# A hybrid layer (selective scan, FFN, block attention, FFN): another chunking, another layout of the scan's operands, and another way for the weights of the first chunk

### What is the reference?

```python
x = L0_attn_a_x                                    # (8, 2048, 1024)
x = x + mamba(layernorm(x), ...)                   # itself returns its input + out
x = x + ffn(layernorm(x), ...)
x = x + attention(layernorm(x), ...)
x = x + ffn(layernorm(x), ...)

def mamba(x, ...):
    xn = (x - mu) * lax.rsqrt(var + EPS) * gamma + beta
    xz = jnp.einsum('bld,ed->ble', xn, W_in) + b_in          # 1024 -> 4096
    xin, z = (xz[..., :ED], xz[..., ED:])                    # ED = 2048
    xc = _silu(depthwise causal convolution of xin, 15 taps, + conv_b)
    xdbl = jnp.einsum('ble,re->blr', xc, W_x)                # 2048 -> 96
    dt_low, Bm, Cm = 64, 16 and 16 columns of xdbl
    delta = jax.nn.softplus(jnp.einsum('blr,er->ble', dt_low, W_dt) + b_dt)
    A = -jnp.exp(A_log)                                      # (2048, 16)
    def step(h, inp):                                        # one token
        dA = jnp.exp(d_t[..., None] * A)
        dBx = d_t[..., None] * B_t[:, None, :] * x_t[..., None]
        h = h * dA + dBx                                     # state (ED, 16)
        y = jnp.sum(h * C_t[:, None, :], axis=-1)
    y = (y + xc * D_param) * _silu(z)
    return x + jnp.einsum('ble,de->bld', y, W_out) + b_out

def ffn(x, ...):        # 1024 -> 4096 -> 1024, exact GELU, plus low-rank terms m1, m2
    h = x @ W1.T + scale * (x with m1) + b1                  # m1, m2 from tokens 1 to 16
    return gelu(h) @ W2.T + scale * (h with m2) + b2

def attention(x, ...):  # 16 heads of 64, full attention within blocks of 64 tokens
    q, k, v = x @ Wq + bq, x @ Wk + bk, x @ Wv + bv
    softmax(q k^T / sqrt(D)) v, block by block
```

### Which lines change?

- The chunks are 384, 384, 384, 384, 384 and 128 tokens.
- Chunk 0's input-projection and convolution weights are cast in a few large DMAs into buffers that later hold other things (the weight ring of P, xnP, XR, hT, the ring fw), and stored to DRAM as bf16 from there. Chunk 0's convolution output stays in hT and isn't read back.
- The weights of P are converted from float32 DRAM to bf16 DRAM by DMAs of their own, four in flight; P then always loads the bf16 copy.
- A partition of the scan holds one channel, and the 8 segments are 8 states. `delta` is read where it was made: `rep` and DXR are gone. B and C are broadcast to all 128 partitions (16 rows each). TensorE sums the 16 states with an identity of 128 columns.
- The convolution's input is no longer written to DRAM: the shifted copies are taken from xh in SBUF. The 16 tokens ahead of a chunk are projected again (400 columns in place of 384).
- The rings are 3 deep for xh, x4 and the convolution weights, 6 for fw, and x projections run two ahead. The planner's constants and the size of the buffer for DMA descriptors differ.

```diff
...
-NFW = 4
+NFW = 6
+NCW = 3
+NK = 4
+NX = 3
+LX = 2
...
-    nc = bass.Bass("TRN2", target_bir_lowering=False)
+    nc = bass.Bass("TRN2", target_bir_lowering=False, dynamic_dma_scratch_size=4096)
...
-    fxn = sb("fxn", [128, 8, TM], BF16)
+    fxn = sb("fxn", [128, 8, TM + 16], BF16)
+    fh = sb("fh", [128, 8, 16], BF16)
     fw = sb("fw", [128, NFW, 1024], BF16)
-    cw = sb("cw_sb", [128, 2, 512], BF16)
-    xh = sb("xh", [128, 2, TM], BF16)
-    x4 = sb("x4", [128, 2, 4, TM + 12], BF16)
+    cw = sb("cw_sb", [128, NCW, 512], BF16)
+    xh = sb("xh", [128, NX, TM + 16], BF16)
+    x4 = sb("x4", [128, NX, 4, TM + 12], BF16)
...
-    DXR = sb("DXR", [128, 3, 2, 3 * TM // 2], F32)
     dA = sb("dA", [128, 2, 8 * (TM + 2)], F32)
     U = sb("U", [128, 3, 8 * (TM + 2)], BF16)
-    bcB = sb("bcB_sb", [128, 4, TM], BF16)
-    bcC = sb("bcC_sb", [128, 4, TM], BF16)
+    bcB = sb("bcB_sb", [128, 16, TM], BF16)
+    bcC = sb("bcC_sb", [128, 16, TM], BF16)
...
+    wkeep = [("o", m) for m in range(8)] + [("1a", m) for m in range(16)] + [("2a", m) for m in range(16)]
+    wkeep += [("q", m) for m in range(8)] + [("v", m) for m in range(4)]
...
+    XG = [("fs0", 0, 1), ("fs1", 1, 2), ("fd0", 2, 4), ("fd1", 4, 6), ("fd2", 6, 8), ("fd3", 8, 10), ("ft0", 10, 13),
+          ("ft1", 13, 16)]
+    ZG = [("za0", 0, 1), ("zb0", 1, 3), ("zc0", 3, 6), ("zc1", 6, 9), ("ze0", 9, 13), ("zc2", 13, 16)]
+    CG = [("ca0", 0, 1), ("cb0", 1, 4), ("cb1", 4, 8), ("cb2", 8, 12), ("cb3", 12, 16)]
...
+    def wx0(a, b):
+
+        if b <= 10:
+            return wp.rearrange("p a b -> p (a b)")[:, a * 1024:b * 1024]
+        if b <= 13:
+            return xnP.rearrange("p a b -> p (a b)")[:, (a - 10) * 1024:(b - 10) * 1024]
+        return fw.rearrange("p a b -> p (a b)")[:, (a - 10) * 1024:(b - 10) * 1024]
+
+    def wz0(a, b):
+
+        if b <= 3:
+            return fw.rearrange("p a b -> p (a b)")[:, a * 1024:b * 1024]
+        if b <= 13:
+            return wp.rearrange("p a b -> p (a b)")[:, (a - 3) * 1024:(b - 3) * 1024]
+        return xnP.rearrange("p a b -> p (a b)")[:, (a - 13) * 1024:(b - 13) * 1024]
+
+    def wc0(a, b):
+
+        if b <= 12:
+            return XR.rearrange("p a b -> p (a b)").bitcast(BF16)[:, 512 * a:512 * b]
+        return hT[:, 16 * chunks[0] + 512 * (a - 12):16 * chunks[0] + 512 * (b - 12)]
...
             def x4_load(c):
-                sl = c % 2
+                n = 16 * k + c
+                sl = n % NX
                 sy.wait_ge(*sv("xe", k, c))
-                sy.dma_start(out=d_xin[c, :, 16 + t0:16 + t0 + T], in_=xh[:, sl, 0:T]).then_inc(*at("xst%d" % sl, k, c, by=16))
-                yield k, 0.06
-                if c >= 2:
-                    sy.wait_ge(*sv("fm", k, "c", c - 2))
-                elif k >= 1:
-                    sy.wait_ge(*sv("fm", k - 1, "c", c + 14))
-                sy.wait_ge(*sv("xst%d" % sl, k, c))
+                if n >= NX:
+                    sy.wait_ge(*sv("fm", (n - NX) // 16, "c", (n - NX) % 16))
                 for s in range(4):
+                    a = xh[32 * s:32 * s + 32, sl, 1:T + 13]
                     sy.dma_start(out=x4[:, sl, s, 0:T + 12],
-                                 in_=bass.AP(d_xin.tensor, (c * 128 + 32 * s) * XP + 1 + t0, [[XP, 32], [1, 4], [1, T + 12]])
-                                 ).then_inc(*at("x4%d" % sl, k, c, by=16))
+                                 in_=bass.AP(a.tensor, a.offset, [a.ap[0], [1, 4], [1, T + 12]])
+                                 ).then_inc(*at("xq%d" % sl, n, by=16))
...
-        def rep(g):
-            k, c, T = kc(g)
-            sy.wait_ge(*sv("dx", g))
-            for h in range(2):
-                p = 2 * g + h
-                if p >= 3:
-                    sy.wait_ge(*sv("da", p - 3))
-                    sy.wait_ge(*sv("bx", p - 3))
-                for i in range(2):
-                    s = 2 * h + i
-                    sy.dma_start(out=DXR[:, p % 3, i, 0:3 * T // 2],
-                                 in_=DX[32 * s:32 * s + 32, g % 2, 0:3 * T // 2].rearrange("p (o t) -> p o t", o=1).to_broadcast((32, 4, 3 * T // 2))
-                                 ).then_inc(*at("rp%d" % (p % 3), p, by=16))
-
-        def bc_load(k, which):
+        def bc_load(k, which, h):
             T, t0 = chunks[k], T0[k]
-            dst, name = (bcB, "bcB") if which == 0 else (bcC, "bcC")
-            if which == 0:
+            dst, name = (bcB, "bcB%d" % h) if which == 0 else (bcC, "bcC%d" % h)
+            if which == 0 and h == 0:
                 sy.wait_ge(*sv("rows", k))
             if k >= 1:
-                sy.wait_ge(*sv("bx" if which == 0 else "cg", 32 * k - 1))
-            for j in range(4):
-                sy.dma_start(out=dst[:, j, 0:T],
-                             in_=bass.AP(d_rows.tensor, (16 * which + 4 * j) * LT + t0, [[0, 32], [LT, 4], [1, T]])
-                             ).then_inc(*at(name, k, by=16))
+                sy.wait_ge(*sv("bx" if which == 0 else "cg", 32 * k - 2 + h))
+            sy.dma_start(out=dst[:, 8 * h:8 * h + 8, 0:T],
+                         in_=bass.AP(d_rows.tensor, (16 * which + 8 * h) * LT + t0, [[0, 128], [LT, 8], [1, T]])
+                         ).then_inc(*at(name, k, by=16))
...
+        def cast_x(name, a, b):
+            gp.dma_start(out=wx0(a, b).rearrange("p (c t) -> p c t", t=1024),
+                         in_=h_win[a:b, :, :].rearrange("c p t -> p c t")).then_inc(*at(name, by=16))
+
+        def cast_conv(name, a, b):
+            gp.dma_start(out=wc0(a, b).rearrange("p (c t) -> p c t", t=512),
+                         in_=h_cw[a:b, :, :].rearrange("c p t -> p c t")).then_inc(*at(name, by=16))
+
+        def cast_z(name, a, b):
+            if a >= 3:
+                gp.wait_ge(*sv("wx"))
+                gp.wait_ge(*sv("fm", 0, "x", 9 if b <= 13 else 12))
+            gp.dma_start(out=wz0(a, b).rearrange("p (c t) -> p c t", t=1024),
+                         in_=h_win[16 + a:16 + b, :, :].rearrange("c p t -> p c t")).then_inc(*at(name, by=16))
+
+        for x, c in ((0, 0), (1, None), (2, 1), (3, 2), (4, None), (5, 3), (6, 4), (7, None)):
+            cast_x(*XG[x])
+            yield 0, 0.6
+            if c is not None:
+                cast_conv(*CG[c])
                 yield 0, 0.6
-            if i < 16:
-                cast_conv(i)
-                yield 0, 0.6
-            if i >= 2:
-                keep(i - 2)
-                yield 0, 0.6
-            if 1 <= i <= 16:
-                keep_conv(i - 1)
-                yield 0, 0.6
+        for n, a, b in ZG[:2]:
+            cast_z(n, a, b)
+            yield 0, 0.6
+        for n, a, b in XG:
+            gp.wait_ge(*sv(n))
+        for a, b in ((0, 10), (10, 13), (13, 16)):
+            gp.dma_start(out=d_win[a:b, :, :].rearrange("c p t -> p c t"),
+                         in_=wx0(a, b).rearrange("p (c t) -> p c t", t=1024)).then_inc(*at("wx", by=16))
+        yield 0, 2.4
+        for n, a, b in ZG[2:]:
+            cast_z(n, a, b)
+            yield 0, 0.6
+        for n, a, b in CG:
+            gp.wait_ge(*sv(n))
+        for a, b in ((0, 12), (12, 16)):
+            gp.dma_start(out=d_cw[a:b, :, :].rearrange("c p t -> p c t"),
+                         in_=wc0(a, b).rearrange("p (c t) -> p c t", t=512)).then_inc(*at("cx", by=16))
+        yield 0, 1.2
+        for n, a, b in ZG:
+            gp.wait_ge(*sv(n))
+        for a, b in ((0, 3), (3, 13), (13, 16)):
+            gp.dma_start(out=d_win[16 + a:16 + b, :, :].rearrange("c p t -> p c t"),
+                         in_=wz0(a, b).rearrange("p (c t) -> p c t", t=1024)).then_inc(*at("wz", by=16))
+        yield 0, 1.8
...
+    def gpsimd_S(gp):
+        for i, (kind, m) in enumerate(wkeep):
+            if i >= NK:
+                gp.wait_ge(*sv("wk%d" % (i % NK), i - NK))
+            gp.dma_start(out=psrc(kind, m, d_wp, d_qv), in_=psrc(kind, m, h_wp, h_qv)).then_inc(*at("wk%d" % (i % NK), i, by=16))
+            yield 0, 0.6
+
     def gpsimd_P(gp):
-        def new(i):
-            return plist[i][0] == 0 and plist[i][1] not in ("1b", "2b")
-
-        def keep(i):
-
-            k, kind, m = plist[i]
-            gp.wait_ge(*sv("wc%d" % (i % NW), i))
-            gp.dma_start(out=psrc(kind, m, d_wp, d_qv), in_=wp[:, i % NW, :]).then_inc(*at("wt%d" % (i % NW), i, by=16))
-
         for i, (k, kind, m) in enumerate(plist):
             sl = i % NW
             if i >= NW:
                 gp.wait_ge(*sv(*prel(i - NW)))
-                if new(i - NW):
-                    gp.wait_ge(*sv("wt%d" % sl, i - NW))
-            if new(i):
-                gp.dma_start(out=wp[:, sl, :], in_=psrc(kind, m, h_wp, h_qv)).then_inc(*at("wc%d" % sl, i, by=16))
             else:
-                if k <= 1:
-                    a = pidx[(0, kind.replace("b", "a"), m)]
-                    gp.wait_ge(*sv("wt%d" % (a % NW), a))
```

(123 more changed lines are left out.)

271 lines of the change are left out of this document (133 added, 138 removed), and 11 rows, old and new, of the table SEMS.

### What did one profiled run look like?

The page is one execution under the profiler, slowest core; times in us unless marked ns, Lnnn a source line. Parts: engine busy times, 40 slices in busy tenths (PEclk is TensorE's granted clock), DMA queues, the critical chain, the costliest instruction groups (busy, mean ns, idle before and its releaser), DMA issues.

```text
span 3122.2 us, 53791 instructions; the slowest of 8 cores (3085.3 to 3122.2 us)
## 1 busy us (share of the span) xinstructions
PE 2056.7 (66%) x18464; PEld 1410.4 (45%) x18464; DVE 2151.4 (69%) x1818; ACT 1738.2 (56%) x2950; POOL 481.6 (15%) x904
## 2 busy tenths in 40 slices
PE   1333554465543678976878977868868678667868
PEld 0222222243332554643554644645644556435757
DVE  2007898668678588898788888888889788870020
ACT  1116775566444557676648577558668466550222
POOL 2221110111210111111111111111111111101211
PEclk9996776777876888997889989979979889878979
DMA  7756675979993687765688766777766756535545
GB/s 133 151 135 179 186 201 144 223 190 237 244 251 120 198 292 211 240 200 170 171 262 222 223 195 198 216 216 214 221 183 205 228 163 189 154 98 193 193 159 196
DMA packets 339085, 609.06 MB, mean 195 GB/s; under 512 B 42730, under 2 KB 209066, under 8 KB 338818
## 3 DMA queue, kind: packets, MB, share of 16 engines
q0 software_dynamic: 107312, 365.62, 40.1%
q1 hardware_dynamic: 231508, 240.01, 28.7%
HBM read 462.13 MB, written 80.97 MB: 174 GB/s over the span
## 4 chain that ended last, share of the span: by engine, by line
PE 41%; DMA 22%; ACT 15%; issue 8%; SPq 7%; DVE 6%; ACTq 0%; DVEq 0%; POOLq 0%
PE PB L1410 17%; PE PB L1457 10%; ACT dA L1141 7%; DMA d_xin<-xh 6%; PE FB L1301 5%; DMA x<-d_xin 4%; SPq L386 3%; DMA XS<-d_xs 3%; PE PB L1494 2%; DVE U L808 2%; DMA hT<-d_yg 2%; ACT L1141 2%; PE FB L1320 1%; SPq L462 1%; DMA d_xs<-xs 1%
## 5 line engine op out<-in xcount | busy, mean ns | idle before, releaser
L808 DVE TENSOR_TENSOR_SCAN U<-dA,U 128x3088 bf16<-128x3088 f32 (+1 forms) x192 | 1128.0, 5875 | 100.2 <-ACT dA L1141 99.8
L1141 ACT ACTIVATE dA<-DXR,Aq 128x384 f32<-128x384 f32 (+1 forms) x1536 | 742.2, 567 | 160.9 <-DVE U L808 81.8
L1410 PE MATMUL PB<-wp_sb,hT 128*128 128x256 bf16 x5120 | 609.1, 278 | 105.3 <-DMA hT<-d_yg 68.0
L1410 PEld LDWEIGHTS PB<-wp_sb,hT 128*128 128x128 bf16 x5120 | 509.9, 100 | 185.0 <-issue 115.1
L1457 PE MATMUL PB<-xnP,wp_sb 128*128 128x384 bf16 (+1 forms) x3072 | 543.0, 325 | 61.2 <-ACT hT L1229 60.9
L1301 PE MATMUL FB<-fxn,fw 128*128 128x384 bf16 (+1 forms) x1536 | 336.4, 379 | 154.6 <-ACT xs L1096 100.3
L655 POOL DMA_DIRECT2D wp_sb<-d_wp x392 | 207.2, 529 | 1406.8 <-PE PB L1457 744.5
L1457 PEld LDWEIGHTS PB<-xnP,wp_sb 128*128 128x128 bf16 x3072 | 313.2, 103 | 239.1 <-issue 102.7
L792 DVE TENSOR_TENSOR U<-DXR,bcB_sb 128x3072 bf16<-128x3072 bf16 (+1 forms) x192 | 302.1, 1576 | 160.0 <-DMA DXR<-DX 146.7
L1301 PEld LDWEIGHTS FB<-fxn,fw 128*128 128x128 bf16 x1536 | 167.6, 116 | 299.3 <-issue 243.9
L824 DVE TENSOR_TENSOR U<-U,bcC_sb 128x3072 bf16<-128x3072 bf16 (+1 forms) x192 | 302.3, 1574 | 0.3
(11 more groups left out here) (123 smaller groups left out, 2205.5 us busy)
## 6 DMA issues: line engine op xcount, KB each, us to landing
wp_sb<-d_wp POOLq DMA_DIRECT2D x392, 512.0 KB, 5.0
DXR<-DX SPq DMA_DIRECT2D x256, 288.0 KB, 6.2
fw<-d_win POOLq DMA_DIRECT2D x160, 256.0 KB, 4.5
wp_sb<-d_qv POOLq DMA_DIRECT2D x60, 512.0 KB, 5.4
x<-d_xin SPq DMA_DIRECT2D x256, 99.0 KB, 3.7
DXR<-DX SPq DMA_DIRECT2D x128, 192.0 KB, 4.3
wp_sb<-wp POOLq DMA_DIRECT2D x40, 512.0 KB, 14.2
d_wp<-wp_sb POOLq DMA_DIRECT2D x40, 512.0 KB, 13.2
```

The lines of the kernel that those rows point to most:

```text
L808: ve.tensor_tensor_scan(out=u, data0=dA[:, p % 2, 0:8 * (T + 2)], data1=u, initial=0.0, op0=ALU.mult, op1=ALU.add).then_inc(*at("scan", p))
L1141: a = ac.activation(out=seg(dA, p % 2, T)[:, 4 * h + j, 2:T + 2], in_=DXR[:, p % 3, h, 0:T], func=AF.Exp, scale=Aq[:, col:col + 1])
L1410: m = te.matmul(out=PB[:, b, q2 * 256:(q2 + 1) * 256], lhsT=lhs(pc * 8 + kk, j), rhs=w[:, kk * 256:(kk + 1) * 256], start=(pc == 0 and kk ...
```

### How fast was the old version?

| | us |
|---|---|
| median of 3 runs | 3146.64 |
| lowest, highest | 3127.3, 3203.66 |
| profiled execution, its own time | 3123.76 |
| its span, slowest core (core 5) | 3122.2 |
| TensorE matmul busy | 2056.7 (66%) |
| VectorE busy | 2151.4 (69%) |
| ScalarE busy | 1738.2 (56%) |
| GpSimd busy | 481.6 (15%) |
| DMA moved | 609.06 MB, mean 195 GB/s |

### What was expected?

VectorE was taken to bound the middle, with TensorE's added work holding chunks at 455 us. 130 + 5 x 455 + 580 = 2985 us profiled; with the median's 23 us offset and something for collisions, 3020 us, range 2910 to 3125.

### What happened to the run time?

Slower: a run takes 3.9% more time than it did.

The changed kernel took 3258.85 us, the median of 4 runs, against 3136.97 for the kernel before. The ratio is 1.039, with a 95% interval of 1.0333 to 1.0447: slower by 3.9%, where 4% faster was forecast. Ratios leave out the executions in which one die ran at a lower granted clock, and where only a fastest run is given, no interval could be drawn. The profiled execution took 3263.24 us, and its slowest core, core 2, spans 3261.7.

What follows compares the result with a forecast made beforehand.

Steps and rivals of the forecast that it cites:

- what sets the stages: Middle of the kernel: VectorE, 417 us busy of 500, is nearest to full, ahead of TensorE at 395.
- its shorter waits: VectorE in the middle: the DXR wait (129 us over 1900) disappears, taking 2 of 5 us of idleness from each full unit.
- 455 us a full chunk: Each of five full chunks of 384 tokens takes 455 us, against 471 before and 440 if VectorE alone set it.
- The bill on TensorE: State sum: 18 full matmuls take 3.4 us, about 2 us more a unit, some 30 us a chunk.
- The start: Before the first scan: direct copies, three slots and weights cast ahead bring it from 240 us to 130.
- The end: After the scan of chunk 4: P of 384 tokens and P of 128 tokens follow, 580 us.
- The two passes: P at the end: about 380 us for 384 tokens and about 200 us for 128 tokens.
- the forecast sum for a profiled execution: Whole kernel: start, five full chunks and end, 130 + 5 x 455 + 580 = 2985 us.

### Why was the prediction wrong?

**The main cause.** The stream of each chunk that runs after the scan (output projection, FFN, attention, FFN) can start only when chunk 0's scan is done, and hardly pauses from there to the end of the kernel: before the change and after it, it takes up a chunk 6 to 24 us after storing the one ahead. It started at 561 us before and at 737 us after, and took 2561 us from there to the end before and 2525 after: 176 - 36 = 140 us, the whole of the difference between the profiled cores. Two causes of the later start are shown, each in one kernel. One is that chunk 0 has 384 tokens in place of 256. In the kernel before with the new chunk sizes and nothing else of the change, the stream started at 698 us and the kernel was 3.0% slower (ratio 1.030); with the constants of the planner, which fixes the order of the steps, refitted to these sizes it started at 701 us and the kernel was 1.1% slower (1.003 to 1.019). The other is the traffic of the weight conversions, DRAM to DRAM, in the changed kernel: with 48 of the 52 conversions left out the stream started at 675 us and the ratio fell from 1.039 to 1.014.

Cut at the scans, the kernel before took 240 us to the first scan, 296 for chunk 0's scan, 1934 for the four full chunks and 652 from chunk 5's first scan to the end, 3122 in all; the changed kernel took 240, 468, 1902 and 652, 3262 in all. So the 172 us more for chunk 0 were met by 32 us fewer in the middle, and by nothing at either end.

Putting the old sizes back into the changed kernel did not cure it. In the order of the change it was then 7% slower than the kernel before (one execution) and not 3.9%; without the 48 conversions its ratio was 1.021 against 1.014, and only in another order was it 18 us faster than with the new sizes (3278 and 3296 us). So the share of the sizes is shown in the kernel before, and in the changed kernel it stays open.

**The step that failed: what sets the stages.** The prediction took VectorE for the pacemaker of the middle, since it is the busiest (417 us of 500), booked its shorter waits as time, and charged 455 us a full chunk. But in the changed kernel VectorE is ahead of the stream behind the scan. Chunk 5's first scan began there at 2610 us, and the post-scan stream took up chunk 4 only at 2703, 12 us after it had begun to store chunk 3; in the kernel before it took it up 22 us after the scan. And with equal sizes VectorE's waits did not get shorter in sum (331 and 334 us over the four stages below): those that disappeared were paid again at other places. The waits of VectorE from chunk 1's first scan to chunk 5's, in the kernel before with the new sizes (682 to 2579 us) and in the changed kernel (708 to 2610):

```profile
DVE U L808 <- ACT dA L1141: 86.4, 24, 10.2
DVE U L792 <- DMA DXR<-DX: 71.3, 15, 14.2
DVE DX L779 <- DMA XS<-d_xs: 52.1, 13, 9.0
DVE XR L959 <- PE PB L1417: 37.0, 25, 6.2
```

```profile
DVE U L849 <- ACT dA L1183: 128.2, 35, 25.5
DVE XR L998 <- PE PB L1479: 72.4, 28, 14.4
DVE DX L819 <- DMA XS<-d_xs: 29.9, 6, 12.1
DVE U L866 <- DMA bcC_sb<-d_rows: 26.7, 4, 10.1
```

The copy to four partitions (DXR) no longer appears, and in its place the waits for dA (the scan's factors, which ScalarE makes) and for TensorE's results grew by 77 us. These four stages took 1897 us in the first kernel and 1902 in the second, with VectorE busy for 1566 and 1568 us: with equal sizes the new layout of the scan brought nothing here. The five full chunks took 2371 us (240 to 2610), 474 each, 96 us more in all.

**The bill on TensorE was right, its weight was not.** About 2 us a unit was forecast; it is 3.05 - 0.91 = 2.1. But with 12 of the 16 matmuls of the state sum left out, 203 us of busy time, the ratio fell by only one point (1.039 to 1.029), some 30 us over six chunks, where the forecast had put 15 us on every full chunk. The Trainium skill says under "TensorEngine Tiling (Array Packing)", Key Properties, that different tiles of the array can load weights and multiply in parallel. The trace agrees: 16 matmuls in four column groups took 0.91 us of busy time a unit, and 16 over the full width take 3.05.

**The start was mis-sized by 110 us.** The trip of the convolution's input through DRAM went, and its wait with it in part: TensorE still waited 61 us for the shifted copies, where it was 80. But the first scan stayed at 240 us in place of the 130 forecast. Part of that is the larger chunk 0: in the kernel before with 384 tokens first, the first scan came at 264 us, so the new start won 24 us for its size. Two waits grew. VectorE stood 51.5 us for the first loads of x, up to 31.7 for one (21.1 before), and TensorE 90 us for the layer norm (60 before, and 66 there with 384 tokens). And the copies landed after 8.0 us in the median (99 KB), where the smaller ones of before (67 KB) took 4.2 from 66 to 190 us. The forecast had counted a shorter path and the same queues; the change filled the queues at the same time (DMA share 0.87 over the first 240 us, 0.68 before). With the conversions begun later the first scan came at 219 us; with 48 of them gone at 218. So they are 20 us of the miss, and the wait for the first loads of x stayed with them gone (52 us). What else is at the start, the large casts above all, was not tried by itself, so the rest stays open.

The Trainium skill, "DMA: Bandwidth & Descriptors", section Queues, rings and completion order, says that each DMA engine goes round between the queues it has work for, a whole packet at a time. A small transfer on SyncE's queue thus has to share with GpSimd's bulk. The trace agrees: stores of 192 KB landed in 7.6 us beside the conversions and in 2.0 without them.

**The end was mis-sized by 72 us.** The two passes themselves came as forecast: 363 us for 384 tokens (380 forecast), 189 us for 128 (200 forecast). What was missing from the sum is the lag: 93 us between chunk 5's first scan (2610) and the take-up of chunk 4 (2703). And halving the last chunk saved only 48 us (237 to 189). TensorE's busy time fell by 72 us there, but it now waited 29 us for weights, which are all loaded again for the smaller chunk, and not at all for them in the last pass of before; the DMA share is 0.70, at 230 GB/s, where it was 0.56 and 184.

**The three misses make the whole.** 110 + 96 + 72 = 278 us, and the forecast sum for a profiled execution was 2985: 2985 + 278 = 3263.

**What stays open.** From the storing of chunk 0 to that of chunk 3 the post-scan stream took 1444 us in the changed kernel, 1370 in the kernel before with the same sizes, and 1343 in the kernel before. Neither the state sum (1435 with a quarter of it) nor the conversions (1445 without 48 of them) explain these 74 us. The order can move this stretch: in the kernel before with the new sizes, refitting it brought 1358 down to 1305 us in the median of the eight cores, where the changed kernel has 1435. Where TensorE had less to do, it waited more: over this stretch it was busy for 1135 us and idle for 308 in the changed kernel, and busy for 1072 and idle for 363 with a quarter of the state sum. And how the planner's fixed order shares in the changed kernel's time is not settled: one other order made it slower (5.5% over the kernel before), while with the old sizes another order was worth 91 us to it.

### What carries over to other kernels?

Where several streams share the engines, look for the one that hardly ever pauses, by comparing when a stage's input was ready with when it was taken up (here 2610 and 2703 us); the busiest engine need not be the pacemaker (VectorE was 85% busy, 397 us of 467, and ahead). If such a stream starts only behind the first chunk, 128 tokens more in that chunk can start it much later (137 us in the kernel before), and the smaller last chunk gave back 48, as its weights are loaded all the same. Bulk conversions in the background are not free: they cost 2.5 points here, mostly by way of the small transfers that an in-order engine waits for.

### What did the runs show of the hardware that was not expected?

SyncE itself can stand while it issues a DMA. In the timeline of SyncE in the changed kernel there are these issues (start, duration), where the median of one is 0.37 us on line 500 and 0.55 us on line 484:

```profile
219.32 1.03 SPq L500 DMA_DIRECT2D bcB_sb<-d_rows  x2
220.40 21.68 SPq L500 DMA_DIRECT2D bcC_sb<-d_rows  x2
242.17 13.24 SPq L484 DMA_DIRECT2D XS<-d_xs  x1
```

They stand behind the loads of 768 KB that lay B and C out over 128 partitions. From 215 to 285 us SyncE's own queue took 57.5% of the DMA engines' time, and GpSimd's 8.7%. With 48 conversions left out the same two places took 21.51 and 14.25 us, so this is not the conversions' doing. In the kernel before B and C came in loads of 64 KB, and SyncE stood for no more than 4.05 us at four of them together. What this costs the changed kernel was not tried.

And a bulk transfer in another engine's queue stretches a small one far more than its size suggests: beside the conversions one store of 192 KB took 30.57 us to land (median of five 7.6), and without them the median is 2.0. From 598 to 652 us GpSimd's queue took 85.6% of the DMA engines' time.
